# Edge counts with three destinations to a column, added as bytes

## What was changed

Three destinations share a column instead of two: with ND = 209, destination d goes to column d mod 209 with the value 1, 256 or 65536, and each 32-bit sum holds three byte counts. VectorE adds these bytes to the matrix by a view with a stride of four bytes. As 256 edges of a step could fill one byte beyond 255, the last place of the second tile of each of the 80 paired steps is left out of the step's product; the 80 left-out edges are laid out on partitions through a small table in DRAM and counted by five further products, one for each bucket (made in steps 4 to 6), copied by ScalarE and added by VectorE in steps 14 to 18. TensorE and ScalarE now write out 8 first steps (before 2 and 4), VectorE 20 (before 14).

```diff
-ND = NP // 2
-ODD = 65536.0
+THIRDS = 3
+ND = (N + THIRDS - 1) // THIRDS
+NB = THIRDS * ND
+LATE_HOTS, LATE_SUMS, LATE_ADDS = 3, 4, RESIDUAL_FROM + 2 * C
...
-        acc_adj = edge("acc_adj", [NC, C * NP], F32)
+        acc_adj = edge("acc_adj", [NC, C * NP + NB - NP], F32)
...
+        late_table = loop("late_table", [SOLO, 4, 2], F32)
+        late_bucket = loop("late_bucket", [SOLO, C], F32)
+        late_src = loop("late_src", [SOLO, C, NC + 1], BF16)
+        late_dst = loop("late_dst", [SOLO, ND + 1], BF16)
+        late_pairs = loop("late_pairs", [NC, C, ND], I32)
...
+        def by_thirds(pairs):
+            return pairs.bitcast(U8).rearrange("p (n v) -> p v n", v=4)[:, 0:THIRDS, 0:ND]
+        def counts_of(b):
+            return acc_adj[:, bass.ds(b * NP, NB)].rearrange("p (v n) -> p v n", v=THIRDS)
...
+            sp.wait_ge(cols_ready, COLS)
+            for v, table in enumerate((srccol[P - 1:P], dstcol[P - 1:P], dstval[P - 1:P], bucket_row[:].bitcast(F32))):
+                sp.dma_start(late_dram[:, v], table[:, 0:2 * SOLO].rearrange("o (t j) -> o t j", j=2)).then_inc(late_saved, 16)
+            sp.wait_ge(late_saved, 64)
+            sp.dma_start(late_table[:], late_dram).then_inc(late_in, 16)
...
+                if t.reg is None and LATE_SUMS <= t.c < LATE_SUMS + 3:
+                    i = t.c - LATE_SUMS
+                    act.wait_ge(late_mm, i + 1)
+                    n = min(2, C - 2 * i)
+                    act.activation(late_pairs[:, 2 * i:2 * i + n], ps[0:NC, 7, 0:n * ND].rearrange("p (b n) -> p b n", b=n),
+                                   ACT.Copy).then_inc(late_out, 1)
-            steps(act, STEPS, edge_step, lead=4)
+            steps(act, STEPS, edge_step, lead=8)
...
-                for j in range(2):
-                    mm = pe.matmul(ps[0:NC, 6, 0:ND], oh_srcb[s][:, j, 0:NC], oh_dst[s][:, j, 0:ND], start=j == 0, stop=j == 1)
+                for j, used in enumerate((P, P - 1)):
+                    mm = pe.matmul(ps[0:NC, 6, 0:ND], oh_srcb[s][0:used, j, 0:NC], oh_dst[s][0:used, j, 0:ND],
+                                   start=j == 0, stop=j == 1)
                 mm.then_inc(scat_mm, 1)
+            def late_sums(i):
+                pe.wait_ge(late_hots_made, 1 + C)
+                if i:
+                    pe.wait_ge(late_out, i)
+                for n, b in enumerate(range(2 * i, min(2 * i + 2, C))):
+                    mm = pe.matmul(ps[0:NC, 7, n * ND:n * ND + ND], late_src[:, b, 0:NC], late_dst[:, 0:ND],
+                                   start=True, stop=True)
+                mm.then_inc(late_mm, 1)
...
+                if t.reg is None and LATE_SUMS <= t.c < LATE_SUMS + 3:
+                    late_sums(t.c - LATE_SUMS)
-            steps(pe, STEPS, edge_step)
+            steps(pe, STEPS, edge_step, lead=8)
...
-            dve.tensor_scalar(dstval[:], odd_i[:], ODD - 1.0, 1.0, ALU.mult, ALU.add).then_inc(cols_ready, 1)
+            for v in range(2):
+                at = float(DST_FROM + (v + 1) * ND)
+                dve.tensor_scalar(shift_by[v][:], dst_of[:], at, float(ND), ALU.is_ge, ALU.mult).then_inc(cols_ready, 1)
+                dve.tensor_scalar(value_of[v][:], dst_of[:], at, float(255 * 256 ** v), ALU.is_ge, ALU.mult).then_inc(cols_ready, 1)
...
-                adj = acc_adj[:, bass.ds(b * NP, NP)]
+                adj = counts_of(b)
...
-                dve.tensor_tensor(adj, pairs_i[s][:].bitcast(U16)[:, 0:NP], adj, op=ALU.add).then_inc(flushed, 1)
+                dve.tensor_tensor(adj, by_thirds(pairs_i[s][:]), adj, op=ALU.add).then_inc(flushed, 1)
+            def late_hots():
+                dve.wait_ge(late_in, 16)
+                dve.tensor_tensor(late_bucket[:], iota_d[0:SOLO, 0:C],
+                                  late_table[:, 3, 1:2].bitcast(I32).to_broadcast([SOLO, C]), op=ALU.is_equal).then_inc(late_bucket_known, 1)
+                dve.tensor_scalar(late_dst[:], iota_d[0:SOLO], late_table[:, 1, 1:2], late_table[:, 2, 1:2],
+                                  ALU.is_equal, ALU.mult).then_inc(late_hots_made, 1)
+                dve.wait_ge(late_bucket_known, 1)
+                for b in range(C):
+                    dve.tensor_scalar(late_src[:, b], iota_s[0:SOLO], late_table[:, 0, 1:2], late_bucket[:, b:b + 1],
+                                      ALU.is_equal, ALU.mult).then_inc(late_hots_made, 1)
+            def late_add(t):
+                b = t.c - LATE_ADDS
+                dve.wait_ge(late_out, b // 2 + 1)
+                dve.wait_ge(flushed, t.c - 1)
+                dve.tensor_tensor(counts_of(b), by_thirds(late_pairs[:, b]), counts_of(b), op=ALU.add).then_inc(late_added, 1)
+                dve.wait_ge(late_added, b + 1)
...
+                if t.reg is None and t.c == LATE_HOTS:
+                    late_hots()
+                if t.reg is None and LATE_ADDS <= t.c < LATE_ADDS + C:
+                    late_add(t)
-            steps(dve, STEPS - 1, edge_step, lead=RESIDUAL_FROM + 2 * C, trail=2)
+            steps(dve, STEPS - 1, edge_step, lead=LATE_ADDS + C + 1, trail=2)
```

More of the change, by code:

```diff
@@ L10 @@
 I32 = mybir.dt.int32
-U16 = mybir.dt.uint16
+U8 = mybir.dt.uint8
 ALU = mybir.AluOpType
@@ L208, in build @@
         ctx.enter_context(nc.sbuf_tensor("arena", [P, end - base - 64], mybir.dt.uint8))
-        size = {F32: 4, F32R: 4, I32: 4, BF16: 2, F16: 2, U16: 2}
+        size = {F32: 4, F32R: 4, I32: 4, BF16: 2, F16: 2}
         class Region:
@@ L373, in build @@
         dst_of = late_sort("dst_of", [P, TILES], F32)
+        shift_by = [late_sort(f"shift_by{i}", [P, TILES], F32) for i in range(2)]
+        value_of = [late_sort(f"value_of{i}", [P, TILES], F32) for i in range(2)]
+        dst_left = late_sort("dst_left", [P, TILES], F32)
         assert late_sort.at <= tail_pre.at - 2 * K * F * 4
@@ L415, in build @@
         assert lin2.at <= adj_t_end
-        acc3 = acc_adj[:, :].rearrange("p (c n) -> p c n", c=C)
+        acc3 = acc_adj[:, 0:C * NP].rearrange("p (c n) -> p c n", c=C)
         agg3 = acc_agg[:, :].rearrange("p (c n) -> p c n", c=C)
@@ L422, in build @@
         fold_dram = nc.dram_tensor("fold_dram", [FOLDS, P, K * F], F32, kind="Internal").ap()
+        late_dram = nc.dram_tensor("late_dram", [SOLO, 4, 2], F32, kind="Internal").ap()
         x_in, edges_in, dst_in, small_in, h_saved = sem("x_in"), sem("edges_in"), sem("dst_in"), sem("small_in"), sem("h_saved")
@@ L454, in build @@
         pairs_out, agg_flushed = sem("pairs_out"), sem("agg_flushed")
+        late_saved, late_in, late_bucket_known, late_hots_made = (
+            sem("late_saved"), sem("late_in"), sem("late_bucket_known"), sem("late_hots_made"))
+        late_mm, late_out, late_added = sem("late_mm"), sem("late_out"), sem("late_added")
         wstage_in, w_split, pads_ready = sem("wstage_in"), sem("w_split"), sem("pads_ready")
@@ L466, in build @@
         NODE_WEIGHTS = len(WEIGHTS) + len(WEIGHT_CHUNKS)
+        COLS = 10
         block = ctx.enter_context(nc.Block())
@@ L1721, in _ @@
             dve.tensor_tensor(src_up[:], slot_s[:], tile_base[:], op=ALU.subtract).then_inc(cols_ready, 1)
-            dve.tensor_scalar(dstval[:], odd_i[:], ODD - 1.0, 1.0, ALU.mult, ALU.add).then_inc(cols_ready, 1)
+            for v in range(2):
+                at = float(DST_FROM + (v + 1) * ND)
+                dve.tensor_scalar(shift_by[v][:], dst_of[:], at, float(ND), ALU.is_ge, ALU.mult).then_inc(cols_ready, 1)
+                dve.tensor_scalar(value_of[v][:], dst_of[:], at, float(255 * 256 ** v), ALU.is_ge, ALU.mult).then_inc(cols_ready, 1)
             dve.wait_ge(cols_ready, 1)
             dve.tensor_scalar(src_rel[:], src_up[:], P - 1, None, ALU.bitwise_and).then_inc(cols_ready, 1)
-            dve.tensor_scalar(dstcol[:], half_up[:], float(-DST_FROM // 2), None, ALU.add).then_inc(cols_ready, 1)
-            dve.wait_ge(cols_ready, 3)
+            dve.wait_ge(cols_ready, 4)
+            dve.scalar_tensor_tensor(out=dst_left[:], in0=dst_of[:], scalar=float(-DST_FROM), in1=shift_by[0][:],
+                                     op0=ALU.add, op1=ALU.subtract).then_inc(cols_ready, 1)
+            dve.wait_ge(cols_ready, 6)
             dve.scalar_tensor_tensor(out=srccol[:], in0=slot_q[:], scalar=0.0, in1=src_rel[:],
                                      op0=ALU.is_gt, op1=ALU.mult).then_inc(cols_ready, 1)
-            dve.wait_ge(cols_ready, 5)
+            dve.scalar_tensor_tensor(out=dstval[:], in0=value_of[0][:], scalar=1.0, in1=value_of[1][:],
+                                     op0=ALU.add, op1=ALU.add).then_inc(cols_ready, 1)
+            dve.wait_ge(cols_ready, 7)
+            dve.tensor_tensor(dstcol[:], dst_left[:], shift_by[1][:], op=ALU.subtract).then_inc(cols_ready, 1)
+            dve.wait_ge(cols_ready, COLS)
             dve.wait_ge(consts_ready, 12)
@@ L1786, in flush_adj @@
                     for j in range(2):
-                        adj = acc_adj[:, bass.ds(b[j] * NP, NP)]
+                        adj = counts_of(b[j])
```

(7 more changed lines are left out.)

## What the kernel has to compute

```python
# layer 0: per edge
edge_feature = silu(edge_attr @ We1 + be1) @ We2 + be2
msg = edge_feature * h[dst]
agg = segment_sum(msg, src, 625)
# layers 1 to 3: neighbour sums over the same edges
fwd = segment_sum(h[src], dst, 625)     # = counts.T @ h
bwd = segment_sum(h[dst], src, 625)     # = counts @ h
```

## Baseline

| what | before |
|---|---|
| median of 3 runs | 1156.27 us (1155.58 to 1157.21) |
| profiled execution, its own time | 1155.25 us |
| its span in the profile | 1153.5 us |
| TensorE busy | 1135.2 us (98%) |
| VectorE busy | 848.1 us (74%) |
| ScalarE busy | 666.3 us (58%) |
| GpSimd busy | 406.4 us (35%) |
| share of TensorE in the chain that ended last | 90% |

### Profiler output for the unedited kernel

The page is one execution under the profiler, slowest core; times in us unless marked ns, Lnnn a source line. Parts: engine busy times, 40 slices in busy tenths (PEclk is TensorE's granted clock), DMA queues, the critical chain, the costliest instruction groups (busy, mean ns, idle before and its releaser), DMA issues.

```text
span 1153.5 us, 20475 instructions
## 1 busy us (share of the span) xinstructions
PE 1135.2 (98%) x6097; PEld 952.3 (83%) x6097; DVE 848.1 (74%) x1485; ACT 666.3 (58%) x1351; POOL 406.4 (35%) x536
## 2 busy tenths in 40 slices
PE   9999999999999999999999999999999999999998
PEld 5677888888888888888888888888889788898786
DVE  9995788877777777777777777877888234177665
ACT  2666666767676767676766767676734123141362
POOL 2005565555565555555554555552000000002000
PEclk9999999999999999999999999999999999999999
DMA  8743522222222222222222222222101102022101
GB/s 253 290 151 123 210 87 72 86 73 83 76 76 83 79 81 77 82 71 87 70 89 70 86 73 80 79 76 52 47 1 68 43 20 89 0 74 73 46 1 46
DMA packets 27830, 95.86 MB, mean 83 GB/s; under 512 B 6629, under 2 KB 6879, under 8 KB 23698
## 3 DMA queue, kind: packets, MB, share of 16 engines
q0 software_dynamic: 18592, 54.42, 15.7%
q1 hardware_dynamic: 9072, 40.84, 10.2%
q10 hardware_dynamic: 130, 0.13, 0.1%
HBM read 86.52 MB, written 8.85 MB: 83 GB/s over the span
## 4 chain that ended last, share of the span: by engine, by line
PE 90%; DVE 6%; ACT 2%; issue 1%; DMA 0%; POOL 0%; DVEq 0%; ACTq 0%; POOLq 0%
PE ps L1026 13%; PE ps L1027 13%; PE ps L1028 13%; PE ps L1019 10%; PE ps L1020 9%; PE ps L1021 9%; PE ps L1034 3%; PE ps L1033 3%; PE ps L1124 3%; PE ps L1123 3%; PE ps L1128 2%; PE ps L1141 1%; PE ps L1284 1%; DVE ended L1638 1%; PE ps L1063 1%; DVE hot_hi L1632 1%
## 5 line engine op out<-in xcount | busy, mean ns | idle before, releaser
L1026 PE MATMUL ps<-we_hi,s_hi 128*128 128x512 f32 x664 | 267.4, 403 | 0.0
L1027 PE MATMUL ps<-we_lo,s_hi 128*128 128x512 f32 x664 | 259.8, 391 | 0.0
L1028 PE MATMUL ps<-we_hi,s_lo 128*128 128x512 f32 x664 | 259.7, 391 | 0.0
L599 POOL DMA_INDIRECT xg<-h_dram,node_picks x166 | 175.4, 1056 | 96.7 <-POOL node_picks L589 65.3
L737 ACT ACTIVATE m_hi<-msg 128x512 fp32r<-128x512 f32 x166 | 105.0, 632 | 168.2 <-DVE msg L1744 93.2
L593 POOL DMA_INDIRECT rbf<-in_edge,edge_picks x166 | 173.0, 1042 | 50.5 <-issue 36.3
L1749 DVE TENSOR_TENSOR m_lo<-msg,m_hi 128x512 fp32r<-128x512 f32 x166 | 115.0, 693 | 60.0 <-ACT m_hi L737 60.0
L1737 DVE TENSOR_TENSOR s_lo<-s,s_hi 128x1024 fp32r<-128x1024 f32 x83 | 101.7, 1225 | 69.2 <-ACT s_hi L731 45.2
L1028 PEld LDWEIGHTS ps<-we_hi,s_lo 128*128 128x128 f32 x664 | 124.7, 188 | 27.4
L1026 PEld LDWEIGHTS ps<-we_hi,s_hi 128*128 128x128 f32 x664 | 125.0, 188 | 21.4
L1027 PEld LDWEIGHTS ps<-we_lo,s_hi 128*128 128x128 f32 x664 | 125.3, 189 | 20.6
(11 more groups left out here) (307 smaller groups left out, 2440.1 us busy)
## 6 DMA issues: line engine op xcount, KB each, us to landing
fold_dram<-folded SPq DMA_DIRECT2D x6, 1024.0 KB, 5.3
wstage<-fold_dram SPq DMA_DIRECT2D x6, 1024.0 KB, 4.9
stage<-in_fold_a SPq DMA_DIRECT2D x3, 1024.0 KB, 16.6
stage<-in_fold_b SPq DMA_DIRECT2D x3, 1024.0 KB, 24.0
w_raw<-in_nodew SPq DMA_DIRECT2D x3, 1024.0 KB, 7.5
wstage<-in_selfw SPq DMA_DIRECT2D x3, 1024.0 KB, 5.0
rbf<-in_edge,edge_picks POOLq DMA_INDIRECT x166
xg<-h_dram,node_picks POOLq DMA_INDIRECT x166
```

The lines of the kernel that those rows point to most:

```text
L599: pool.indirect_dma_start(xg[t.slot][:, j], None, h_dram, bass.IndirectOffsetOnAxis(ap=node_picks[t.slot][:, j:j + 1], axis=0)).then_inc(x ...
L1026: pe.matmul(outp, lh, rh, start=False, stop=False, skip_group_check=True)
L1027: pe.matmul(outp, lh, rl, start=False, stop=False, skip_group_check=True)
L1028: return pe.matmul(outp, ll, rh, start=False, stop=False, skip_group_check=True)
```

## Timing with the edit

The edit hardly moved the run time (-0.36%).

| what | before | after |
|---|---|---|
| median of 7 runs each | 1156.07 us (1155.35 to 1157.38) | 1151.96 us (1151.04 to 1153.64) |
| ratio | | 0.9964, 95% interval 0.9953 to 0.9975 |
| profiled execution, its own time | 1155.25 us | 1152.30 us |
| its span | 1153.5 us | 1150.5 us |

The account below looks back on a forecast made before the run. TensorE's gapless products were taken to bound the 83 edge steps; 6.8 - 0.5 - 1.0 = 5.3 us off 1156.27 gives 1151.0 us, 8 times in 10 between 1148.8 and 1155.2.

Parts of the forecast that it names:

- The columns: TensorE's count products in the edge steps: 209 columns instead of 313 save 0.041 us on each of 166, 6.8 us.
- Lighter work of VectorE and ScalarE: Shorter one-hots and count copies relieve both engines, which have room in the steady steps; no gain was booked.
- The five products of the places apart: Five further TensorE count products for the edges counted apart give back 0.5 us.
- The stalls of the early steps: Seven small VectorE operations (step 3) and three ScalarE copies (steps 4 to 6) ahead of the silu: 1.0 us lost.
- the rest: No cost booked: added table operations before the loop and the five late adds fall into idle time.
- The way to slower: VectorE's count add, reading bytes four apart, half as long again: 0.3 us of a step shows, near 1176 us; slower 0.10.

Follow-up runs that it names:

- with the wait filled: Nine idle 128-column products put into TensorE's wait for the first gathered edge rows: changed kernel so edited 1151.12 us, kernel before so edited 1156.74 us.

## Afterwards

### Why the prediction held, and which of its terms did not

**The columns: right in mechanism and nearly in size.** The prediction said that TensorE's stream sets the time of the edge steps, that a count product costs 0.39 ns a column without a floor down to 166 columns, and that 166 products save 0.041 us each, 6.8 us. After the change two products of a pair start 0.088 us apart instead of 0.134, and a steady step takes 8.27 us instead of 8.35. In a kernel that kept the lighter one-hots and copies and left out the 80 edges counted apart, the time was 1151.24 us with 209 columns and 1157.91 us with the products widened back to 313. That is the main cause of the outcome, shown: 104 columns fewer in two products of every step, worth 6.0 us by the ratios to the kernel before (1.0013 and 0.9961), 6.7 by the medians and 6.1 by the edge steps of the two traces (677.8 and 671.7 us), where 6.8 was forecast. Lighter work of VectorE and ScalarE has no part in it: with 313 columns the step was back at 8.35 us, however light they were.

**The five products of the places apart (the 80 left-out edges): right, 0.5 us.** The three steps that hold them are 0.58 us longer than in the kernel without them.

**The stalls of the early steps: mis-sized.** The prediction put 1.0 us on seven small VectorE operations and three ScalarE copies ahead of the silu, because a weight load of TensorE waits 0.29 us in an early step of the kernel before. They cost 0.1 us. Without everything counted apart the kernel took 1151.24 us against 1151.96, 0.7 us in all where 1.5 was forecast. Two things were overlooked. In the kernel before, that wait stands behind the first three count pairs alone, in steps of 8.7 to 8.8 us; the steps that got the products and copies take 8.35 us there and hold no such wait. And VectorE waits twice in the step that got the small operations, in the kernel before 0.70 us for m_hi and 0.48 us for s_hi; they are listed with 1.84 us, and the step took 8.67 us with them and 8.69 without. That the copies, 0.33 to 0.50 us each, cost hardly anything is seen in the step times; why is not shown.

**No term for the rest: missed.** With 313 columns again and nothing counted apart, the changed kernel was 1.2 us slower than the kernel before by the medians, 0.13% by the ratio (0.04% to 0.23%, so 0.5 to 2.7 us). The prediction had the added table operations and the written-out steps at nothing. In ratios: columns -0.52% (6.0 us where 6.8 was forecast), places apart with their stalls +0.03% (0.4 us where 1.5 was), the rest +0.13% (1.5 us where nothing was), in all -0.36%. Each ratio is known to 0.10% to 0.16% either way, so the split is rough. That its sum of 5.3 us came near the 4.1 measured is luck in part: these errors nearly cancel.

Where the rest lies stays open. It is not in the steps: from the first count pair to the last they took 677.8 us in the profiled execution of that wide kernel and 678.2 in the kernel before. Ahead of the steps the two traces differ by 2.2 us, and nearly all of that is the clock. In the four traces in which TensorE kept 2.4 GHz behind its wait for gathered rows (the kernel before, plain and with the wait filled; the changed kernel with the wait filled, and without the places apart) the first pair starts at 130.6 to 131.1 us, whichever kernel it is. In the three in which it fell to 1.2 GHz there (the changed kernel, the wide one, and the kernel before with its products narrowed) it starts at 132.7 to 132.9. So the low stretch costs 2.0 us, it is not tied to the change, and the added table operations cost nothing that shows. Behind the steps the wide kernel took 0.9 us longer at the same granted clock (0.83 in the first 10 us of both), in small gaps.

More frequent low stretches are not it either, as far as the runs' mean granted clocks tell: the wide kernel's ten runs have 0.9966 on average, the thirteen of the kernel before taken with them 0.9959. The written-out steps themselves were not tried alone.

**The way to slower did not come.** It was that the add of bytes four apart would be half as long again. It took 807 ns against 809.

### What to carry to other kernels

Where one engine's stream is gapless, count its columns: the distance from one product's start to the next's, not the listed length, is the price of a product, and a denser packing of what it counts comes off the time nearly in full (here 6.0 to 6.7 us of 6.8). Before small operations on another engine are booked as stalls, see whether the wait that they would lengthen stands in the steps that get them, and add up that engine's waits there: here operations listed with 1.84 us went into 1.2 us of waits and the step grew no longer. For a gain of some tenths of a per cent, undo the one part alone and look also at the time outside the steps, where a clock that falls behind a wait can cost as much as a term of the sum (here 2.0 us).

### What the runs showed of the hardware

- VectorE's add of 627 bytes read with a stride of four bytes took 807 ns, of 626 packed 16-bit values 809 ns, with the same float32 partner.
- TensorE's wait of 2.20 to 2.33 us for the first gathered rows was followed by a few microseconds at 1.2 GHz in three traces and by none in two: they came behind 2.30, 2.30 and 2.33 us and stayed away behind 2.20 and 2.25. Where they came, the edge steps began 2.0 us later. The page on TensorE of the Trainium skill ("TensorE: Matmul & The Clock Gate", section "What's actually happening") has the lower clock as the state of an engine that was idle. These traces agree for some executions only.
- In the kernel before, thirteen runs with a mean granted clock of 0.998 took 1155.6 us on average and eight with 0.993 took 1158.0 us.
- The pace of the narrowed step was 8.27 us in two traces and 8.29 in two others (the changed kernel with the wait filled, the kernel before with narrow products), with the same columns; the cause was not looked for. Over 76 steps that is some 1.3 us, of the order of the spread of the runs.
